# Gates of a mixture-of-experts FFN: from 0/1 matmuls and ScalarE copies to DMA broadcasts through DRAM, with a third PSUM accumulator

**Trace summary.** How to read it: one execution, slowest core, us unless ns; L and a number is a source line. 1 busy time by engine, 2 the same in 40 slices (tenths; PEclk the granted TensorE clock), 3 DMA queues, 4 the chain that set the end, 5 groups by cost and what they waited for, 6 DMA issues and landing times. The chain is left out here.

```text
span 365.6 us, 5265 instructions; the slowest of 8 cores (361.6 to 365.6 us)
## 1 busy us (share of the span) xinstructions
PE 326.2 (89%) x1652; PEld 244.5 (67%) x1652; DVE 265.2 (73%) x589; ACT 257.5 (70%) x501; POOL 221.0 (60%) x197
## 2 busy tenths in 40 slices
PE   0777998789989998868999999999999989988996
PEld 0645775567767885446677668655776659877995
DVE  3489679976987778679798777732466438999664
ACT  4346778558678764438976984899879958867783
POOL 6545667774564445642455765878656735785573
PEclk9988999999999999969999999999999999999999
DMA  5622200110000320200200020000000006000000
GB/s 161 186 57 48 69 1 0 30 73 0 0 2 0 73 45 0 59 0 2 58 3 0 1 59 2 2 2 0 2 0 3 0 0 232 0 2 1 16 0 16
DMA packets 12186, 11.01 MB, mean 30 GB/s; under 512 B 1216, under 2 KB 10112, under 8 KB 11904
## 3 DMA queue, kind: packets, MB, share of 16 engines
q1 hardware_dynamic: 12032, 10.64, 10.7%
q10 hardware_dynamic: 128, 0.03, 0.0%
HBM read 8.28 MB, written 0.26 MB: 23 GB/s over the span
## 5 line engine op out<-in xcount | busy, mean ns | idle before, releaser
L419 POOL TENSOR_TENSOR probs_lo<-probs,probs_hi 128x512 fp32r<-128x512 f32 x69 | 89.2, 1307 | 51.3 <-ACT probs_hi L494 28.7
L838 POOL TENSOR_TENSOR h_lo_f<-h_f,h_hi_f 128x512 fp32r<-128x512 f32 (+1 forms) x64 | 70.3, 1099 | 77.4 <-DVE h_hi_f L736 77.3
L472 ACT ACTIVATE h_f<-ps_hf,b 128x512 f32<-128x512 f32 (+1 forms) x128 | 74.3, 584 | 49.8 <-PE ps_hf L862 48.8
L738 DVE TENSOR_TENSOR h_lo_f<-h_f,h_hi_f 128x512 fp32r<-128x512 f32 (+1 forms) x64 | 53.1, 829 | 23.7 <-ACT h_hi_f L472 23.6
L493 ACT ACTIVATE probs<-ps_s 128x512 f32<-128x512 f32 x64 | 38.5, 602 | 20.7 <-PE ps_s L1031 13.0
L494 ACT ACTIVATE probs_hi<-ps_s 128x512 fp32r<-128x512 f32 x64 | 38.5, 601 | 0.0
L472 ACT ACTIVATE h_hi_f<-ps_hf,b 128x512 fp32r<-128x512 f32 (+1 forms) x64 | 36.9, 577 | 0.0
L703 DVE CUSTOM_DVE_ANT_0 ps_i<-ps_i,mask_q 128x512 f32<-128x512 f32 x48 | 33.2, 715 | 4.7 <-PE ps_i L930 4.4
L1049 PE MATMUL ps_v<-probs_hi,v_hi 128*66 128x512 f32 x80 | 33.8, 422 | 0.0
L1027 PE MATMUL ps_s<-q_both,k_twice 128*128 128x512 f32 x80 | 32.4, 405 | 1.2 <-ACT probs_hi L494 1.2
L736 DVE CAST h_hi_f<-h_f 128x512 fp32r<-128x512 f32 (+1 forms) x64 | 30.3, 474 | 3.2 <-ACT h_f L472 3.0
(11 more groups left out here) (272 smaller groups left out, 848.9 us busy)
## 6 DMA issues: line engine op xcount, KB each, us to landing
raw<-in_w SPq DMA_DIRECT2D x24, 256.0 KB, 5.2
q_max<-q_both SPq DMA_DIRECT2D x4, 512.0 KB, 4.4
x_rows<-in_x SPq DMA_DIRECT2D x2, 256.0 KB, 4.8
raw<-in_wq SPq DMA_DIRECT2D x1, 512.0 KB, 3.6
shared<-in_wo SPq DMA_DIRECT2D x1, 512.0 KB, 4.2
raw<-in_wk SPq DMA_DIRECT2D x1, 256.0 KB, 2.7
out_x<-x_rows SPq DMA_DIRECT2D x2, 128.0 KB, 1.9
raw<-in_wv SPq DMA_DIRECT2D x1, 128.0 KB, 3.8
```

The source lines that it names most:

```text
L419: ops.tensor_tensor(now.probs_lo[:, n % ATT_LAG, :], now.probs[:, n % ATT_LAG, :], now.probs_hi[:, n % ATT_RING, :].bitcast(F32), ALU.subt ...
L472: last = nc.scalar.activation(out[:, ring(m), 0:width], now.ps_h[m % H_BANKS][:, 0:width], ACT.Relu, bias=b1[:, n:n + 1])
L738: nc.vector.tensor_tensor(now.h_lo[:, ring(m), 0:width], now.h[:, ring(m), 0:width], now.h_hi[:, ring(m), 0:width].bitcast(F32), ALU.subtr ...
L838: nc.gpsimd.tensor_tensor(now.h_lo[:, ring(m), 0:width], now.h[:, ring(m), 0:width], now.h_hi[:, ring(m), 0:width].bitcast(F32), ALU.subtr ...
```

**Timings so far.**

| | before |
|---|---|
| time, median of 3 runs | 367.58 us (367.33 to 368.13) |
| profiled execution, span of the slowest core | 365.6 us (cores 361.6 to 365.6) |
| TensorE matmul busy | 326.2 us (89%), 1652 matmuls |
| VectorE busy | 265.2 us (73%), 589 instructions |
| ScalarE busy | 257.5 us (70%), 501 instructions |
| GpSimd busy | 221.0 us (60%), 197 instructions |
| DMA moved | 11.01 MB, mean 30 GB/s |

**Task.**

```python
def _L0_ffn_ref(x, Wr, W1, b1, W2, b2):
    ...
    probs = jax.nn.softmax(xf @ Wr, axis=-1)
    top_v, top_i = jax.lax.top_k(probs, TOP_K)
    gates = top_v / jnp.sum(top_v, axis=-1, keepdims=True)
    cw = jnp.sum(gates[:, :, None] * jax.nn.one_hot(top_i, E, dtype=x.dtype), axis=1)
    out = jnp.zeros_like(xf)
    for e in range(E):
        h = jax.nn.relu(xf @ W1[e] + b1[e])
        y = h @ W2[e] + b2[e]
        out = out + cw[:, e:e + 1] * y
    return out.reshape(x.shape)
...
x = x + 0.5 * _L0_ffn_ref(_layernorm(x, axis=-1), ...)
x = x + _L0_attn_ref(_layernorm(x, axis=-1), ...)
x = x + 0.5 * _L0_ffn_ref(_layernorm(x, axis=-1), ...)
```

**Change tried.** The gate rows no longer pass TensorE and ScalarE. VectorE writes the gates expert-major and transposes them in blocks of 32 by 32; SyncE's queue stores them as rows to a scratch tensor in DRAM and loads them back broadcast to 128 partitions, two experts at a time for chunks of 512 tokens and four at a time for chunks of 256. The PSUM bank of the spreading matmul becomes a third accumulator of the second layer, so an accumulator is written again three experts later instead of two. The transposes, the spreading matmuls, the copies, the split of the gates into parts and the constants for them go.

```diff
@@ -42,7 +42,9 @@
...
 CHUNKS = (TPC, TPC, TPC // 2, TPC // 2)
 HALVES = SEQ // CHUNK
-NORM_STEPS, ROUTE_STEPS = 3, 15
+NORM_STEPS, ROUTE_STEPS = 3, 14
+Y_BANKS = 3
+GATE_SLOTS = 4
 STEPS = [(i, g, kt) for i in range(SLOTS_Q) for g in range(KV_HEADS) for kt in range(2 * i + 2)]
 LAST_STEP = {(i, g): n for n, (i, g, kt) in enumerate(STEPS)}
@@ -104,8 +106,6 @@
...
                 else:
                     self.do(*what)
-            if n % FSL == FSL - 1:
-                self.do("spread", c, n // FSL)
             self.do("second", s)
...
@@ -132,16 +132,14 @@
...
             at.setdefault(n, []).append(what)
-        put(1, "item", "gatesT", 0)
         for n, e in zip((3, 3, 9, 14, 17, 20), range(2, EXPERTS)):
             put(n, "weights", e)
...
         put(12, "item", "xT", 1)
         put(15, "item", "logits", 1)
-        for s in range(15):
-            put(15 + s * 9 // 15, "route", 1, s)
-        put(28, "item", "gatesT", 1)
+        for s in range(14):
+            put(15 + s * 9 // 14, "route", 1, s)
         self.chunk(0, at, following=True)
         at.clear()
@@ -198,8 +196,7 @@
...
         put(54, "item", "xT", 4)
         put(58, "item", "logits", 2)
-        spread([("route", 2, s) for s in range(15)], 58, 71)
-        put(76, "item", "gatesT", 2)
+        spread([("route", 2, s) for s in range(14)], 58, 71)
         for i, (a, b, c) in enumerate(((1, 3, 4), (2, 4, 6), (2, 4, 10))):
...
@@ -299,7 +295,7 @@
...
         earlier = sb("earlier", [P, EXPERTS, EXPERTS])
         minus_half = sb("minus_half", [P, TPC])
-        spread_r = sb("spread_r", [2 * EXPERTS, EXPERTS, P], F32R)
+        gate_all = sb("gate_all", [P, GATE_SLOTS * CHUNK])
         b1 = sb("b1", [P, EXPERTS * FSL])
         b2 = sb("b2", [P, EXPERTS])
@@ -329,10 +325,8 @@
...
         twice_sum = sb("twice_sum", [P, TPC])
         inverse = sb("inverse", [P, TPC])
-        gate = sb("gate", [P, TPC, EXPERTS])
-        gate_hi = sb("gate_hi", [P, TPC, EXPERTS], F32R)
-        gate_parts = sb("gate_parts", [P, TPC, 2 * EXPERTS])
-        gateT = sb("gateT", [2 * EXPERTS, 2, CHUNK], F32R)
+        gate = sb("gate", [P, EXPERTS, TPC])
+        gate_cols = sb("gate_cols", [P, EXPERTS * TPC])
         shared = sb("shared", [P, 4 * CHUNK])
@@ -352,7 +346,8 @@
...
         consts, masked = sem("consts"), sem("masked")
         wr_upper, wr_lower = sem("wr_upper"), sem("wr_lower")
-        spread_set = sem("spread_set")
+        gates_out = sem("gates_out")
+        gate_in = [[sem(f"gate_in{c}_{k}") for k in range(4 if c < HALVES else 2)] for c in range(2 * HALVES)]
         w1_upper, w2_upper, w1_lower, w2_lower = sem("w1_upper"), sem("w2_upper"), sem("w1_lower"), sem("w2_lower")
         own_upper, own_lower = sem("own_upper"), sem("own_lower")
...
@@ -392,6 +386,17 @@
...
             return e if c < HALVES or e < KEPT else EXPERTS + e - KEPT
+        def gate_of(c, e):
+
+            if c < HALVES:
+                return gate_all[:, (e % GATE_SLOTS) * CHUNK:(e % GATE_SLOTS + 1) * CHUNK]
+            width = CHUNKS[c] * P
+            return gate_all[:, e * width:(e + 1) * width]
+
+        def gate_landed(c, e):
+
+            return gate_in[c][e // (EXPERTS // len(gate_in[c]))], 16
+
         def ring(m):
...
@@ -472,15 +473,6 @@
...
                                             bias=b1[:, n:n + 1])
             last.then_inc(relu_done, 1)
-
-        def act_gates(act, c, e):
-            E, width = EXPERTS * c + e, CHUNKS[c] * P
-
-            act.wait_ge(spread_done, E + 1)
-            if E >= 2:
-
-                act.wait_ge(gated_ready, E - 1)
-            nc.scalar.activation(now.gate_all[:, e % 2, 0:width], now.ps_g[:, 0:width], ACT.Copy).then_inc(spread_ready, 1)
         def act_exp(act, n):
...
@@ -635,22 +625,18 @@
...
             elif stage == 12:
                 after(13)
-                nc.vector.tensor_tensor(gate[:, some], picked[:, some], over(inverse), ALU.mult).then_inc(routed, 1)
-            elif stage == 13:
+                nc.vector.tensor_tensor(gate[:].rearrange("p e t -> p t e")[:, some], picked[:, some], over(inverse),
+                                        ALU.mult).then_inc(routed, 1)
+            else:
                 after(14)
-                nc.vector.tensor_copy(gate_hi[:, some], gate[:, some]).then_inc(routed, 1)
-            else:
-                after(15)
                 if c >= 1:
-                    dve.wait_ge(*done("gatesT", c - 1))
-                nc.vector.tensor_copy(gate_parts[:, some, 0:EXPERTS], gate_hi[:, some].bitcast(F32))
-                nc.vector.tensor_tensor(gate_parts[:, some, EXPERTS:], gate[:, some], gate_hi[:, some].bitcast(F32),
-                                        ALU.subtract).then_inc(gate_ready, 1)
+                    dve.wait_ge(gates_out, 16 * c)
+                nc.vector.transpose(gate_cols[:], gate[:].rearrange("p e t -> p (e t)")).then_inc(gate_ready, 1)
         def dve_read(dve, x):
             src, free = now.bank[x.bank], item_free[x.bank]
-            if x.kind in ("gatesT", "maxT"):
+            if x.kind == "maxT":
                 return
             if x in HI:
...
@@ -752,8 +738,8 @@
...
                 dve.wait_ge(*done("lastT", c - 1))
-            nc.vector.scalar_tensor_tensor(out=now.gated[:, e % 2, 0:width], in0=now.ps_y[e % 2][:, 0:width],
-                                           scalar=b2[:, e:e + 1], in1=now.gate_all[:, e % 2, 0:width], op0=ALU.add,
+            nc.vector.scalar_tensor_tensor(out=now.gated[:, e % 2, 0:width], in0=now.ps_y[E % Y_BANKS][:, 0:width],
+                                           scalar=b2[:, e:e + 1], in1=gate_of(c, e), op0=ALU.add,
                                            op1=ALU.mult).then_inc(gated_ready, 1)
@@ -881,11 +867,6 @@
...
                     nc.tensor.matmul(out, xT_hi[:, k % 2, cols], wr_parts[:], start=True, stop=False)
                     last = nc.tensor.matmul(out, xT_lo[:, k % 2, cols], wr_parts[:], start=False, stop=True)
-            elif x.kind == "gatesT":
-
-                pe.wait_ge(gate_ready, x.a + 1)
-                for t in range(CHUNKS[x.a]):
-                    last = nc.tensor.transpose(dst[0:2 * EXPERTS, t * P:(t + 1) * P], gate_parts[:, t, :], ident[:])
             elif x.kind == "sumT":
@@ -978,31 +959,19 @@
...
                           xT_hi[:, slot, 0:width], xT_lo[:, slot, 0:width], x_lower).then_inc(h_done, 1)
-        def pe_spread(pe, c, e):
-            E, width = EXPERTS * c + e, CHUNKS[c] * P
-            if e == 0:
-
-                pe.wait_ge(*freed("gatesT", c))
-                pe.wait_ge(spread_set, 1)
-            if E >= 1:
-
-                pe.wait_ge(spread_ready, E)
-            nc.tensor.matmul(now.ps_g[:, 0:width], spread_r[:, e, :], gateT[:, c % 2, 0:width], start=True,
-                             stop=True).then_inc(spread_done, 1)
-
         def pe_second(pe, s):
             c, n = divmod(s, HSTEPS)
...
             width, r = CHUNKS[c] * P, ring(s)
             if f == 0:
-                if EXPERTS * c + e >= 2:
-
-                    pe.wait_ge(gated_ready, EXPERTS * c + e - 1)
+                if EXPERTS * c + e >= Y_BANKS:
+
+                    pe.wait_ge(gated_ready, EXPERTS * c + e - Y_BANKS + 1)
                 pe.wait_ge(w2_lower, split_of(c, e) + 1)
             pe.wait_ge(lo_odd if s % 2 else lo_even, s // 2 + 1)
-            fs, out = slice(f * P, (f + 1) * P), now.ps_y[e % 2][:, 0:width]
+            fs, out = slice(f * P, (f + 1) * P), now.ps_y[(EXPERTS * c + e) % Y_BANKS][:, 0:width]
             nc.tensor.matmul(out, now.w[e][2][:, fs], now.h_hi[:, r, 0:width], start=(f == 0), stop=False)
             nc.tensor.matmul(out, now.w[e][2][:, fs], now.h_lo[:, r, 0:width], start=False, stop=False)
...
@@ -1083,10 +1050,27 @@
...
                          w2_in[e].rearrange("(f p) d -> p f d", p=P)).then_inc(w2_in_sem[j], 16)
+        def store_gates(sp, c):
+
+            sp.wait_ge(gate_ready, c + 1)
+            sp.dma_start(gate_rows[c].rearrange("e (t b j) -> b (e t) j", b=4, j=32), gate_cols[:]).then_inc(gates_out, 16)
+
+        def load_gates(sp, c, k):
+
+            some = EXPERTS // len(gate_in[c])
+            before = EXPERTS * c + some * (k + 1) - (GATE_SLOTS if c < HALVES else EXPERTS)
+            if before > 0:
+
+                sp.wait_ge(gated_ready, before)
+            sp.wait_ge(gates_out, 16 * (c + 1))
+            width = CHUNKS[c] * P
+            at = gate_all[:, some * k % GATE_SLOTS * CHUNK:] if c < HALVES else gate_all[:, some * k * width:]
+            sp.dma_start(at[:, 0:some * width].rearrange("p (e t) -> p e t", e=some),
+                         gate_rows[c, some * k:some * (k + 1), 0:width].partition_broadcast(P)).then_inc(gate_in[c][k], 16)
+
         def ffn_banks(psum, tag):
-            now.ps_g = psum(f"ps_g{tag}")
             now.ps_h = [psum(f"ps_h{tag}{n}") for n in range(H_BANKS)]
-            now.ps_y = [psum(f"ps_y{tag}{n}") for n in range(2)]
```

(66 more changed lines are left out.)

**After the run.** Change in run time: -0.93%.

The changed kernel takes 364.19 us (median of 4 runs, 363.42 to 364.75), 0.9907 of the time before (95% interval 0.9887 to 0.9928). It is faster by 3.4 us, where 7.2 us was forecast; 364.19 us lies just inside the upper end of the stated range. One execution of the kernel before (391.51 us) and one each of the first two experiments (376.59 and 369.50 us) ran in a slower state, with one die at a lower clock, and are left out of every median here. The profiled execution took 364.63 us and its slowest core spans 362.6 us.

A forecast was written before the change was run, and what follows sets the result against it. TensorE was taken as tightest over most of the FFN layers, VectorE in chunk 2. Gains of 4.0, 1.0 and 2.5 us, together 7.5 us, less 0.3 us for late gates, gave 360.4 us, range 356.5 to 364.5.

The forecast's parts named there:

- The freed TensorE slots: Both FFN layers: 32 spreading matmuls removed; 4.0 us back in the first layer, 1.0 in chunk 2, 2.5 in chunk 3.
- the tightest place: Chunk 3's first gates: ready about 336 us, landing 340.5 to 345 us, first use 342.98 us; 0.3 us charged.
- The landing: Chunk 3's gates: one 512 KB load takes 4.4 us, the store ahead at most the same.
- the 60%: First layer: TensorE also waits for weight splits and lowered activations, so 60% of 6.7 us counts, 4.0 us.
- VectorE limits chunk 2 and TensorE chunk 3: Second layer: VectorE limits chunk 2, so about 1.0 us returns; chunk 3 returns the full 8 x 0.31 us = 2.5 us.
- The third accumulator: Second layer's accumulators: a third one removes a wait that is rarely last; no size given.
- The strongest case against: Each chunk's first gates land 3 us late behind weight loads; four VectorE stalls, 12 us lost against 7.5 gained, 372 us.
- The slack elsewhere: Gate loads outside chunk 3's tightest place: slack of several us before use.

The follow-up runs named there:

- the first two experiments: Changed kernel with chunk 3's loads fetching chunk 2's gates early, 360.20 us; changed kernel with chunk 3's second gate load issued once the first landed, 364.67 us.

**Why the gain was forecast at twice its size.**

**The main cause.** The freed TensorE slots were worth what was forecast, and about half of it was given back in one place, so 3.4 us came out where 7.2 us was forecast: the first gates of chunk 3 come too late. They pass through a store and a dependent load, and VectorE, which works in order, stands still until they land (5.32 us on the slowest core). With those gates loaded early, all traffic kept, the kernel took 360.20 us instead of 364.19 us. So this one wait costs 4.0 us, half of the gain that the change has without it (7.7 us, from 367.92 us for the kernel before to 360.20 us in the runs of that comparison).

**The step that failed.** The prediction named chunk 3's first gates as the tightest place, and a VectorE that stands still for them as the danger, and charged 0.3 us for it; it cost 4.0 us. One reading behind that charge was wrong: it took the gating at 342.98 us as chunk 3's first use of the gates. That is the second expert's. The first is one gating earlier in the timeline of the kernel before (both rows are of its slowest core):
```profile
336.17 0.16 DVE L648 TENSOR_TENSOR gate_parts<-gate,gate_hi 128x16 f32<-128x16 f32 x1
...
339.18 0.48 DVE L755 SCALAR_TENSOR_TENSOR gated_f<-ps_yf,b,gate_all_f 128x256 f32<-128x256 f32 x1
```
From gates complete (336.33 us) to their first use there are 2.9 us, not 6.7 us. In the kernel after it is 3.0 us (330.89 to 333.89 us), since both ends moved alike. The landing was put 4.4 to 8.8 us behind the gates, and that held (8.2 us: 2.03 us for the store, 6.18 us for the load), but it was set against the wrong use. With the right row the sum was already there: 8.2 less 3.0 us is 5.2 of the 5.3 us of the stall, and even the earliest landing that the forecast allowed for, 4.4 us, would have been late. The charge was small even by its own row: against a use 6.7 us behind the gates, a landing after 8.2 us is 1.5 us late.

The Trainium skill, page "DMA: Bandwidth & Descriptors", section "Anatomy of one DMA — SWDGE (gpsimd) path", puts a fixed cost of about 2.0 us on a transfer issued by GpSimd, most of it the confirmation that the last byte has landed. The 16 KB store here, issued by SyncE, released its successor after 2.03 us, which agrees. By that section's fit a 512 KB load would take an estimated 2.0 + 1.2 = 3.2 us; the first loads of chunk 3 took 3.8 to 6.3 us on the eight cores of the changed kernel, so the measurement decides.

**What the stall cost on each core.** On the slowest core TensorE paused 3.56 us, then worked at half clock, 1.2 in place of 2.4 GHz, for 3.4 us. Of the changed kernel's cores five show such a clock fall near 340 us. From the last gating of chunk 2 to the last of chunk 3 they took 4.0 to 5.5 us longer than the 22.3 us with the gates loaded early, which is within 0.3 us the length of their stalls (3.9 to 5.4 us). The three cores without a fall took 2.0 to 2.4 us longer, 0.9 us less than their stalls (2.9 to 3.3 us): from the first to the last gating of chunk 3 they needed 19.0 us, where it is 20.0 us with no stall at all and 19.6 to 20.0 us with stall and fall. So a part of the wait was made up afterwards, and the lower clock took that back. What was made up was not traced. The Trainium skill, page "TensorE: Matmul & The Clock Gate", section "HAM oscillation — how this bites in real kernels", tells of the same pattern, a TensorE that waits for DMA and starts the next stretch at the lower clock; the trace agrees, with half clock from 340.03 us on and the first matmul behind the pause at 340.17 us.

**The freed slots.** The forecast gave 4.0 us in the first layer, 1.0 us in chunk 2 and 2.5 us in chunk 3, from slots of 0.42 and 0.31 us for a spreading matmul. Medians of the cores: 3.0 us between the first gating of chunk 0 and the last of chunk 1 (112.8 to 109.8 us) and 0.6 us ahead of them, 1.0 us in chunk 2 (32.1 to 31.1 us), and in chunk 3 without the stall 2.9 us (25.28 to 22.34 us). This part was right in size, in part by luck. The median core reached the last gating of chunk 1 at 145.0 us before and at 142.1 us after, and the two experiments with the same first layer reached it at 142.9 us (chunk 3's gates loaded early) and 141.2 us (second load held back). So the first layer gained 2.1 to 3.9 us from one execution to another, and the 60% that stood behind the forecast of 4.0 us had no row of its own. The slots were also read too small: the matmuls on both sides of a spreading matmul start late too. In the kernel before, slowest core:
```profile
345.14 0.28 PE L862 MATMUL ps_hf<-xT_lo,w_hi 128*128 128x256 f32 x1
345.35 0.38 PE L990 MATMUL ps_gf<-gateT,spread_r 16*128 16x256 f32 x1
345.66 0.39 PE L1006 MATMUL ps_yf<-h_hi_f,w_hi 128*128 128x256 f32 x1
345.88 0.28 PE L1007 MATMUL ps_yf<-h_lo_f,w_hi 128*128 128x256 f32 x1
```
From the first to the last of these rows it is 0.74 us, where two matmuls take 0.23 us elsewhere in the chunk, so one spreading matmul took 0.5 us of TensorE and not 0.31 us. That VectorE limits chunk 2 and TensorE chunk 3 agrees with the kernel before: VectorE was busy 96% of the time from the first to the last gating of chunk 2 (TensorE 91%), and TensorE nearly all of chunk 3 (VectorE 64%), as medians of the cores.

**The third accumulator** was held to remove a wait that is rarely last. With two accumulators in place of three the changed kernel took 364.83 us, so that holds.

**Attention, where nothing was changed,** took 0.9 us more in the median core (156.2 to 157.1 us), and 158 us on four of the eight. Those four ran 6.8 us at half clock from about 291 us on, just behind the end of attention. TensorE has the same gap of 1.35 us between matmuls there before and after. Before, no core shows this fall; with chunk 3's gates loaded early one core does, with the second of chunk 3's gate loads held back until the first had landed four, with two accumulators three. In each of these four executions the slowest core is one of them, and it lost about 2 us against the 156 us of before. The fall has a counterpart: all twelve cores that show it are among the nineteen on which the half-clock stretch near 153 us, behind chunk 1, was 3.4 us long; where that stretch was 6.8 us, as on every core before, none shows it. Cores with the short stretch and no fall took 155 us. The cause was not tested and stays open.

The strongest case against, every chunk's first gates 3 us late and four stalls for them, did not come about: only chunk 3's gates were late. Chunk 2's first load took 3.6 to 8.7 us to land on the eight cores, at its longest more than any first load of chunk 3, but it was issued some 20 us ahead of its use. The slack elsewhere is not several us throughout, though, as the prediction had it: chunk 0's first load was issued at 26.9 us, took 5.1 us and landed 0.5 us ahead of its use at 32.5 us on the slowest core.

**What to carry to other kernels.**

Moving a small result through DRAM frees engines but puts a store and a dependent load in series, here 6 to 8 us. It is free only where the slack from the last producer to the very first consumer is longer; where it was 3 us, the wait took half of the gain. Find that first consumer by counting the rows of the operation from the start of the stage, not by taking the one that looks typical. And ask what stands behind the waiting operation on its in-order engine: here it was the lowering that feeds TensorE, and the wait came back as a pause and a lower clock there.

**What the hardware showed that was not expected.**

- The same 512 KB broadcast load, one of two issued 0.9 us apart, landed after 3.8 to 6.3 us on the eight cores of one execution; alone in flight it still took up to 5.3 us. The store of 16 KB ahead of it took 2.0 us.
- A spreading matmul of 16 rows and 256 columns held 0.31 us of TensorE, where its neighbours of 128 rows start 0.12 us apart. With its effect on the two neighbours it took 0.5 us. Seven slots less in chunk 3 brought 2.6 us with no stall (22.6 to 20.0 us), 0.37 us for each.
- A pause of 3.56 us of TensorE was followed by 3.4 us at half clock; on a core whose pause was 1.13 us the clock did not fall. The length of the pause alone does not decide it: with the second load held back one core paused 2.71 us with no fall, and another 1.96 us with one.
